# Cross-attention second stream: two PSUM banks for the outputs and two for the transposed probabilities, in place of one and three

**Profile.** One profiled execution on the slowest core, in us unless ns is written; L12 is line 12 of the kernel. 1 busy time (PEld: TensorE's weight loads), 2 busy tenths in 40 slices (PEclk: granted clock), 3 DMA queues, 4 the chain that ended last, 5 costly groups with the idle time before them and its releaser, 6 DMA issues. The chain is left out here.

```text
span 4607.6 us, 89417 instructions
## 1 busy us (share of the span) xinstructions
PE 3910.4 (85%) x36730; PEld 2369.2 (51%) x36730; DVE 2465.7 (54%) x4665; ACT 1573.2 (34%) x3005; POOL 902.6 (20%) x1012
## 2 busy tenths in 40 slices
PE   6999897889998878799988787999887837999992
PEld 3666444546664445466644454666444523444441
DVE  3666335766664357666643576767335763222224
ACT  2444125744441257344412573444125710000000
POOL 2333100113331001133310011333100101222220
PEclk8999899999999999999999999999999978999996
DMA  7332258633322586332225863322258613544545
GB/s 245 102 88 83 83 194 305 202 102 102 90 82 83 198 303 202 104 102 86 82 83 205 299 203 107 95 86 81 83 205 301 205 67 91 125 114 125 127 116 167
DMA packets 257093, 659.34 MB, mean 143 GB/s; under 512 B 20752, under 2 KB 70080, under 8 KB 253456
## 3 DMA queue, kind: packets, MB, share of 16 engines
q1 hardware_dynamic: 241264, 616.06, 40.2%
q0 software_dynamic: 15120, 35.46, 4.0%
q10 hardware_dynamic: 320, 2.23, 0.1%
HBM read 384.84 MB, written 210.11 MB: 129 GB/s over the span
## 5 line engine op out<-in xcount | busy, mean ns | idle before, releaser
L481 ACT ACTIVATE sc<-sc,nmax 128x1024 f32<-128x1024 f32 x512 | 587.3, 1147 | 904.0 <-DVE nmax L679 903.2
L445 POOL TENSOR_SCALAR sc<-sc,pinv 128x1024 f32<-128x1024 f32 x512 | 572.5, 1118 | 1357.3 <-DVE pinv L687 1340.5
L951 PE MATMUL psum<-pts,wct 32*64 32x256 f32 x8192 | 470.3, 380 | 69.8 <-PEq L946 64.5
L679 DVE CUSTOM_DVE_ANT_0 sc<-psum,table_a 128x1024 f32<-128x1024 f32 x256 | 313.2, 1224 | 346.7 <-PE psum L935 252.4
L951 PE MATMUL psum<-xall,wct 32*64 32x256 f32 x8192 | 473.4, 380 | 19.2 <-issue 19.1
L785 DVE CUSTOM_DVE_ANT_0 sc<-psum,big 128x896 f32<-128x896 f32 (+7 forms) x512 | 373.3, 748 | 216.2 <-PE psum L1113 177.7
L925 PE MATMUL psum<-xt,w_all 128*128 128x256 f32 x1792 | 419.2, 387 | 15.0 <-PEq L920 15.0
L481 ACT ACTIVATE sc<-sc,xmax 128x896 f32<-128x896 f32 (+7 forms) x512 | 394.5, 772 | 70.1 <-DVE xmax L785 64.7
L951 PEld LDWEIGHTS psum<-pts,wct 32*64 32x64 f32 x8192 | 331.5, 133 | 157.3 <-issue 121.3
L925 PEld LDWEIGHTS psum<-xt,w_all 128*128 128x128 f32 x1792 | 333.0, 191 | 141.1 <-issue 99.9
L455 POOL TENSOR_SCALAR_AFFINE_SELECT big<-big 128x256 f32<-128x256 f32 (+1 forms) x192 | 92.6, 482 | 1325.2 <-DMA big<-skew_d 1325.1
(11 more groups left out here) (160 smaller groups left out, 5634.1 us busy)
## 6 DMA issues: line engine op xcount, KB each, us to landing
wct<-xall SPq DMA_DIRECT2D x576, 128.0 KB, 2.4
big<-skew_d SPq DMA_DIRECT2D x48, 1024.0 KB, 5.2
w_sb<-w_dram SPq DMA_DIRECT2D x48, 1024.0 KB, 5.4
big<-skew_d SPq DMA_DIRECT2D x48, 768.0 KB, 4.4
table_a<-rows_d SPq DMA_DIRECT2D x33, 960.0 KB, 5.6
table_b<-rows_d SPq DMA_DIRECT2D x33, 960.0 KB, 7.7
big<-skew_d SPq DMA_DIRECT2D x32, 896.0 KB, 4.6
big<-skew_d SPq DMA_DIRECT2D x32, 640.0 KB, 4.7
```

What stands on the lines that cost most here:

```text
L445: pool.tensor_scalar(sc[k % 4][:, :], sc[k % 4][:, :], pinv[:, k % 4:k % 4 + 1], 1.0, ALU.mult, ALU.mult).then_inc(probs_scaled, 1)
L481: act.activation(tile, tile, ACT.Exp, bias=least, scale=-1.0, accum_out=total).then_inc(probs_ready, 1)
L679: dve.tensor_tensor_reduce(sc[k % 4][:, :], SLOT[h], table[h][:, off:off + S], -1.0, BIG, ALU.add, ALU.min, nmax[:, k % 4:k % 4 + 1]).then ...
L951: mm = pe.matmul(OSUM[HEAD[h], a, :], v_all[rows, ST * (b % GROUPS) + b // GROUPS, HEAD[h]], ptf[h][rows, QG * b:QG * b + QG], start=(b == ...
```

**Starting point.**

| what | before |
|---|---|
| median of 3 runs | 4609.83 us (4608.87 to 4615.19) |
| the profiled execution's own time | 4609.45 us |
| its span in the trace | 4607.6 us |
| granted TensorE clock, mean | 0.952 |
| busy: PE, DVE, ACT, POOL | 85%, 54%, 34%, 20% |

**Task.**

```python
# 16 heads of 32; x is the normed output of the self-attention, ctx the other sequence
q, k, v = x @ Wq.T + bq, ctx @ Wk.T + bk, ctx @ Wv.T + bv      # split into heads
QK   = einsum('bhsd,bhtd->bhst', q, k)
Srel = skew(einsum('bhsd,ld->bhsl', q, Er))
attn = where(causal, (QK + Srel) / sqrt(32), -inf)
attn = softmax(attn, axis=-1)
out  = einsum('bhst,bhtd->bhsd', attn, v)
x    = layernorm(x + out)
```

**Change tried.** The outputs get banks 6 and 7 in turn, the groups of transposes banks 4 and 5. A group `m` now waits for the copy of group `m - 2`, which is on the same engine as its own, in place of that of `m - 3`; the value products of tile `v` wait for the scaled output of `v - 2` in place of `v - 1`.

```diff
         SLOT = [psum[:, 0:2, :].rearrange("p a n -> p (a n)"), psum[:, 2:4, :].rearrange("p a n -> p (a n)")]
         PT = [psum[:, 4, :], psum[:, 5, :]]
         OB = [psum[:, 6, :], psum[:, 7, :]]
-        TURN = [psum[:, 4, :], psum[:, 5, :], psum[:, 6, :]]
+        TURN = [psum[:, 4, :], psum[:, 5, :]]
         OSUM = psum[:, 4:8, 0:2 * P]
         SPARE = [psum[:, 4:6, 2 * P:4 * P], psum[:, 6:8, 2 * P:4 * P]]
 
...
             return ptf[h].rearrange("p (b t i) -> p b t i", b=KB, t=ST)[:, first:last, t, :]
 
         SCORES = psum[:, 0:4, :].rearrange("p a n -> p (a n)")
-        OT, OTURNED = psum[:, 7, 0:P], psum[:, 7, P:2 * P]
+        OT = [psum[:, 6 + i, 0:P] for i in range(2)]
+        OTURNED = [psum[:, 6 + i, P:2 * P] for i in range(2)]
 
         FIRST_CONSTS = [(rel_sb, rel), (onehot_sb, onehot.rearrange("b (c n) -> b c n", c=4)), (ident[:, :], ident_in)]
         CONSTS = [(wg_sb[:, :, :], wg.rearrange("(c p) e -> p c e", p=P)),
...
                     n = P * min(4, len(heads) * (t + 1) - 4 * g)
                     at = P * (heads[0] * (t + 1) + 4 * g)
                     act.wait_ge(pt_for_act, m // 2 + 1)
-                    act.copy(ptx[v % 2][:, at:at + n], TURN[m % 3][:, 0:n]).then_inc(pt_by_act, 1)
+                    act.copy(ptx[v % 2][:, at:at + n], TURN[m % 2][:, 0:n]).then_inc(pt_by_act, 1)
 
                 def copy_ot(v):
 
                     act.wait_ge(ot_ready, v + 1)
-                    act.copy(ot_sb[:, v % 2, :], OT).then_inc(ot_copied, 1)
+                    act.copy(ot_sb[:, v % 2, :], OT[v % 2]).then_inc(ot_copied, 1)
 
                 def xexp(u, i):
 
...
                     n = P * min(4, len(heads) * (t + 1) - 4 * g)
                     at = P * (heads[0] * (t + 1) + 4 * g)
                     dve.wait_ge(pt_for_dve, m // 2 + 1)
-                    dve.tensor_copy(ptx[v % 2][:, at:at + n], TURN[m % 3][:, 0:n]).then_inc(pt_by_dve, 1)
+                    dve.tensor_copy(ptx[v % 2][:, at:at + n], TURN[m % 2][:, 0:n]).then_inc(pt_by_dve, 1)
 
                 def invert_xsums(v):
 
...
                         dve.wait_ge(x_added, v - 3)
                     scale = xinv[:, HPQ * v:HPQ * v + HPQ].rearrange("p (h a) -> p h a", a=1).to_broadcast([P, HPQ, DH])
                     dve.tensor_tensor(o_part[:, v % 4, :].rearrange("p (h d) -> p h d", h=HPQ),
-                                      OTURNED.rearrange("p (h d) -> p h d", h=HPQ), scale, ALU.mult
+                                      OTURNED[v % 2].rearrange("p (h d) -> p h d", h=HPQ), scale, ALU.mult
                                       ).then_inc(ot_scaled, 1)
 
                 dve.wait_ge(rel_stored[0], 16 * len(range(0, XV, 3)))
...
 
                     _, t, heads = UNITS[u]
                     m = TURN0[u] + g
-                    if m >= 3:
-                        pe.wait_ge((pt_by_dve, pt_by_act)[m % 2], (m - 3) // 2 + 1)
+                    if m >= 2:
+                        pe.wait_ge((pt_by_act, pt_by_dve)[m % 2], (m - 2) // 2 + 1)
                     for i in range(4 * g, min(4 * g + 4, len(heads) * (t + 1))):
                         if i % (t + 1) == 0 or i == 4 * g:
                             pe.wait_ge(probs_ready, FIRST[u] + i // (t + 1) + 1)
                         at = span(u, i // (t + 1)).start + P * (i % (t + 1))
-                        mm = pe.transpose(TURN[m % 3][:, P * (i % 4):P * (i % 4) + P], scx[u % 2][:, at:at + P],
+                        mm = pe.transpose(TURN[m % 2][:, P * (i % 4):P * (i % 4) + P], scx[u % 2][:, at:at + P],
                                           ident[:, :])
                     mm.then_inc((pt_for_act, pt_for_dve)[m % 2], 1)
 
                 def xweigh(v):
 
                     qd, t = v // ST, v % ST
-                    if v >= 1:
-                        pe.wait_ge(ot_scaled, v)
+                    if v >= 2:
+                        pe.wait_ge(ot_scaled, v - 1)
                     pe.wait_ge(pt_by_act, (TURN0[LAST[v] + 1] + 1) // 2)
                     pe.wait_ge(pt_by_dve, TURN0[LAST[v] + 1] // 2)
                     for c in range(t + 1):
                         for h in range(HPQ):
                             at = P * (h * (t + 1) + c)
-                            mm = pe.matmul(OT[DH * h:DH * h + DH, :], xv[:, qd, c, DH * h:DH * h + DH],
+                            mm = pe.matmul(OT[v % 2][DH * h:DH * h + DH, :], xv[:, qd, c, DH * h:DH * h + DH],
                                            ptx[v % 2][:, at:at + P], start=(c == 0), stop=(c == t))
                     mm.then_inc(ot_ready, 1)
 
                 def turn_back(v):
 
                     pe.wait_ge(ot_copied, v + 1)
-                    pe.transpose(OTURNED, ot_sb[:, v % 2, :], ident[:, :]).then_inc(ot_turned, 1)
+                    pe.transpose(OTURNED[v % 2], ot_sb[:, v % 2, :], ident[:, :]).then_inc(ot_turned, 1)
 
                 for u in range(NU + 4):
                     if u < NU:
```

**Effect.** Change in run time: +0.6%.

The changed kernel takes 4640.86 us (median of 5 runs, 4635.13 to 4643.99) against 4615.19 us for the kernel before (median of 5 runs too): ratio 1.006, interval 1.0047 to 1.0073, so slower by 22 to 34 us.

The account below looks back on a forecast made before the run. Next scores start at the later of the maxima or TensorE's own queue. Losses less the gain sum to 1.3 us a quad, times 16 is 21 us, cut to about 18: 4628 us, range 4612 to 4643.

Parts of the forecast that it names:

- Losses only where TensorE's queue ends last: Next scores in each step: start at the later of maxima or TensorE's queue; gains and losses count only where the queue ends last.
- The removed wait: Value products' wait for scaled output, 67.8 us over 96 waits: removal gains about 0.3 us a quad, second unit of t = 4.
- most in t = 1 to 3: Most of the 67.8 us of removed waits stand in these steps, where the maxima come later still; nothing gained there.
- The strongest case against: Short tiles: a third of 67.8 us returns, added waits cost half, about 4597 us; faster by over 0.2% given 0.08.
- 0.6 + 0.45 + 0.25 + 0.3 - 0.3: Second units of t = 7, 6, 5, first of t = 4, less gain in second of t = 4: 1.3 us a quad.
- the 0.6 us for t = 7: Second unit of t = 7: fourth transpose group waits from about 892.2 to 892.80, moving value products and scores by 0.6 us.
- the second unit of t = 5, put at 0.25 us: Second unit of t = 5: added waits on the transposes estimated to cost 0.25 us, by the same reading as t = 7.
- The discount: Quads bound by the skewed loads: a little less loss, taking the total from 21 us to about 18 us.

**Why the prediction was right, and where its sizes were off.**

**The cause.** The kernel is slower because the transposes' groups have two PSUM banks in place of three. The third and fourth group of a step now wait for the copies of the first and second, which ScalarE and VectorE finish only behind their other work of the step, and TensorE stands idle. Four of the twelve steps of a quad grow by 2.0 us together, one shrinks by 0.27 us since its value products no longer wait for the scaled output, and 16 quads of 1.74 us each are the rise from 4615.19 to 4640.86 us, within its interval. With the transposes' part of the change alone the kernel took 4645.07 us, beside 4610.2 us for the kernel before (ratio 1.0084, 1.0063 to 1.0104), and a quad of heads 50.09 us, against 48.08 before. With the changed banks kept and only the value products moved between the two halves of the transposes, TensorE had work during the copies and the kernel took 4619.84 us (1.0022 of before, 1.0012 to 1.0031). The Trainium skill, Perfetto Trace Analysis, section on matmuls, says that independent matmul groups should rotate through different banks so that the eviction of one overlaps the matmuls of the next. The trace agrees, and shows that it takes three banks here: with three no matmul of a transpose was held up by a copy (0.0 us of idle time before them), with two their weight loads waited 46.4 us for ScalarE's copies and 50.1 us for VectorE's.

**Losses only where TensorE's queue ends last.** The prediction held that a wait costs only in steps in which the next scores stand behind TensorE's own value products and not behind the maxima. The steps that it named are the ones that grew: the second units of t = 7, 6 and 5 and the first of t = 4 (4.66 to 5.33, 4.21 to 4.77, 3.81 to 4.21 and 3.94 to 4.32 us), while the first units of t = 5, 6 and 7, whose transposes wait as well, kept 3.95, 4.22 and 4.48 us, and those of t = 0 to 3 their sum of 14.67 us. In two of the four the line was closer than the prediction had it: before the change the next scores of the second unit of t = 5 and of the first of t = 4 were released by the maxima, with TensorE's own queue ready 0.06 and about 0.02 us earlier. That slack was used up first, and only the rest of the wait became a loss.

**The removed wait is worth little.** The forecast was that most of the 67.8 us of waits for the scaled output covers time in which the maxima were late anyway, and that only the second unit of t = 4 gains, by 0.3 us. It gained 0.27 us (4.14 to 3.87), and no other step got shorter: 4 us of 67.8. Of the 67.8 us, which count a wait on the weight loads and again on the matmuls (27.3 us on the matmuls alone), 39.5 stood in the steps of t = 2 and 3 and none in that of t = 1, so "most in t = 1 to 3" holds. The strongest case against, a third of the 67.8 us coming back and half of the added waits, giving 4597 us, did not come.

**Sizes.** The sum was 0.6 + 0.45 + 0.25 + 0.3 - 0.3 = 1.3 us a quad; measured are 0.67 + 0.56 + 0.40 + 0.38 - 0.27 = 1.74. Every loss was read too small, by 0.07 to 0.15 us, and the gain slightly too large. One term is missing from the 0.6 us for t = 7, which ran from 892.2 to the end of the copy at 892.80, and it holds for the others too: from the end of a copy to the next weight load 0.05 us pass. The furthest off is the second unit of t = 5, put at 0.25 us. Before the change its twelve transposes began to load at 874.10, the ninth at about 874.96; ScalarE's copy of the first group ended at 874.80 + 0.58 = 875.38. With the 0.05 that makes a delay of 0.47 us; the value products did begin 0.46 us later in the step (2.98 in place of 2.52), and less the slack of 0.06 the 0.40 measured come out.

**The discount.** From 21 us the prediction went down to 18 for quads bound by the skewed loads. That step was wrong. Only the first quad of each stream is held up by those loads: its step of t = 2 is some 8 us longer than in the others and that of t = 3 1.2 to 1.5 us longer, before and after alike. Its later steps lose what the others lose, and the four first quads became 1.4 to 2.0 us longer. Nothing had to be taken off: 16 x 1.74 = 27.8 us agrees with the 25.7 us between the medians (22 to 34 by the interval).

**The time.** Both errors made the loss too small, 18 us in place of 27.8 by the steps. The forecast was also counted from 4609.83 us, while the kernel before took 4615.19 us in the five runs it is compared with; this makes about 5 of the 13 us between 4628 and the measured 4640.86. That the time still lay inside the range, 2 us below its end at 4643, owes something to luck: the 27.8 us of the steps on top of 4615.19 would have been 4643.

**Which copy.** The prediction put the loss of the second unit of t = 7 on VectorE's copy. With the banks laid so that only VectorE's copies are waited for, that step took 5.34 us, all of the loss; with only ScalarE's, 5.09. VectorE's is the last to end, but ScalarE's alone would already cost 0.43 us. In the second unit of t = 5 it is the other way round: 3.80 against 4.21 us, the loss is all ScalarE's, since the third group there is one that it copies.

**What to carry to other kernels.**

When a buffer moves from one use to another, price both sides by the same test: does the queue that waits end last in that step? A long sum of waits (67.8 us here, 27.3 on the matmuls alone) may be worth 4 us, while a wait that didn't exist before costs all of its length beyond the slack where that queue is the last. And before giving a rotation fewer banks, look whether the engine that waits has other ready work that can stand between the fill of one half and the refill; here the value products, moved between the two halves of the transposes, recovered 1.37 of the 1.74 us a quad.

**What the runs showed of the hardware that was not expected.**

Idle sums and busy sums of TensorE hide such a loss. The idle time before the matmuls of the transposes, the value products and the scores even fell, from 172.9 us (0.0, 30.8 and 142.1) to 159.3 us (50.9, 3.5 and 104.9), and the page shows TensorE busier by 42.3 us (3910.4 to 3952.7) with the same number of instructions, though the kernel is slower. The transposes' matmuls alone grew from 321.9 to 354.6 us busy with their median unchanged at 273 ns: in the second unit of t = 7 the eight of the third and fourth group are drawn as 1.33 us busy, though the weight loads stand idle for 0.26 us in their middle, waiting for VectorE's copy; the eight before them, which have no gap, are drawn as 1.09 us. A releaser's name can deceive as well: 63.1 us of gaps that cost nothing stood under VectorE's copies before and under "issue" after. What shows the loss is the distance from one start of the scores to the next. The Trainium skill, Perfetto Trace Analysis, section on the optimization strategy, says that the same bubble repeating on the engine that should be saturated can mean too few buffers in SBUF or PSUM; the trace agrees, with 112 waits of the weight loads for ScalarE's copies, at the same places in every quad, that the kernel before did not have.
